# Attention scores as two accumulating products on halves of the array, and a maximum taken 512 columns at a time

### What does this kernel compute?

```python
attn = jnp.einsum('bhqd,bhkd->bhqk', q, k) * scale      # 4 x 16 heads, 2048 x 2048 scores each
attn = jax.nn.softmax(attn, axis=-1)
o = jnp.einsum('bhqk,bhkd->bhqd', attn, v)
out = jnp.einsum('bgc,oc->bgo', o.transpose(0, 2, 1, 3).reshape(B, G, C), Wp) + bp
```

### Which lines change?

A score product is cut in two of 48 and 50 rows, which accumulate into the same bank (the second has the rows of the maximum). Each stands on one half of the array (rows from 0 or from 64). The operands of the first part (qa, ka) are also those of the maximum, those of the second (qb, kb) are new; the rows moved by transfers stay as many. Scores 0 and 1 of a slot stand side by side, part by part; scores 2 and 3 each have two maximum products of 512 columns at their side. The maximum is reduced per bank: four reductions of 512 columns a slot instead of two of 1024. Scores have four banks, the maximum and the output product three single ones.

```diff
-    S_BANKS = 3
-    PRODUCT_AT, PRODUCT_EVERY = 9, 3
-    STATS_AFTER = 2
+    S_BANKS, O_BANK, W_BANK, W_BANKS = 4, 4, 5, 3
+    PRODUCTS = TB // 2
+    INVERT_AT, PRODUCT_AT, PRODUCT_EVERY = 6, 12, 2
+    STATS_AFTER = 1
...
-                wide = slots[c % 2].rearrange("p a n -> p (a n)")
+                bank = ps[:, W_BANK + c % W_BANKS, :]
                 step_filled.ready(dve, c)
                 if kind == "max":
-                    step_read.done(dve.tensor_reduce(halves[:, n % 2, index // 2, index % 2:index % 2 + 1], wide, AX_X, ALU.max))
+                    step_read.done(dve.tensor_reduce(pieces[:, n % 2, index // GB, index % GB:index % GB + 1], bank, AX_X, ALU.max))
...
-                if c >= 2:
-                    step_read.ready(pe, c - 2)
+                if c >= W_BANKS:
+                    step_read.ready(pe, c - W_BANKS)
                 if kind == "max":
...
-                    for q in range(2):
-                        a, key = 64 * q, (2 * half + q) * GN
-                        ins = pe.matmul(slot[:, q, :], qm[a:a + MROWS, n % RING, t * P:(t + 1) * P],
-                                        km[a:a + MROWS, n % RING, key:key + GN], start=True, stop=True)
+                    rows = slice(half, half + A_ROWS)
+                    ins = pe.matmul(bank, qa[rows, r, t * P:(t + 1) * P], ka[rows, r, key:key + GN], start=True, stop=True)
...
-                units_in.done(pe.matmul(ps[:, u % S_BANKS, :], ks[0:ROWS + 2, n % RING, t * P:(t + 1) * P],
-                                        qs[0:ROWS + 2, n % RING, q * GN:(q + 1) * GN], start=True, stop=True))
+                if part == 0:
+                    free_bank(u)
+                    rows, r = slice(half, half + A_ROWS), n % A_RING
+                    pe.matmul(to, ka[rows, r, keys], qa[rows, r, tokens], start=True, stop=False)
+                else:
+                    rows, r = slice(half, half + B_ROWS), n % B_RING
...
+                    units_in.done(pe.matmul(to, kb[rows, r, keys], qb[rows, r, tokens], start=False, stop=True))
...
             for g in range(SLOTS):
-                steps = WIDE[g]
-                for one in steps[0:1]:
-                    step(*one)
+                beside = [one for one in WIDE[g] if one[0] == "max"]
                 if g + 1 < SLOTS:
-                    for q in range(GB - 1):
-                        score(g + 1, q)
+                    for part in range(2):
+                        score(g + 1, 0, part, 0)
+                        score(g + 1, 1, part, 64)
+                for part in range(2):
+                    if g + 1 < SLOTS:
+                        score(g + 1, 2, part, 0)
+                    for one in beside[part:part + 1]:
+                        step(*one, half=64)
                 weigh(g)
-                if g + 1 < SLOTS:
-                    score(g + 1, GB - 1)
                 for n in TURNS[g]:
                     turn(n)
-                for one in steps[1:]:
-                    step(*one)
+                for part in range(2):
+                    if g + 1 < SLOTS:
+                        score(g + 1, 3, part, 0)
+                    for one in beside[2 + part:3 + part]:
+                        step(*one, half=64)
+                for one in WIDE[g]:
+                    if one[0] != "max":
+                        step(*one)
```

More of the change, by code:

```diff
@@ L1062, in attention1 @@
     SLOTS = HEADS * TB
[L1063 to L1068, removed]
+    A_ROWS, B_ROWS = 3 * HD, 3 * HD + 2
+    A_RING, B_RING = 3, 2
+    PIECES = GB * TB
+    AHEAD = 28
+    PROLOGUE = PIECES + AHEAD
     TOP_AFTER = 3
-    S_BANKS = 3
-    PRODUCT_AT, PRODUCT_EVERY = 9, 3
-    STATS_AFTER = 2
+    S_BANKS, O_BANK, W_BANK, W_BANKS = 4, 4, 5, 3
+    PRODUCTS = TB // 2
+    INVERT_AT, PRODUCT_AT, PRODUCT_EVERY = 6, 12, 2
+    STATS_AFTER = 1
     def plan():
         wide, turns, stats = ([[] for _ in range(SLOTS)] for _ in range(3))
[L1079 to L1082, removed]
+        for k in range(PROLOGUE, HEADS * PIECES):
+            wide[(k - PROLOGUE) // GB].append(("max", k // PIECES, k % PIECES))
+            if k % PIECES == PIECES - 1:
+                turns[(k - PROLOGUE) // GB + TOP_AFTER].append(k // PIECES)
         for b in range(B - 1):
-            for j in range(GB):
+            for j in range(PRODUCTS):
                 at = (b + 1) * H * TB + PRODUCT_AT + PRODUCT_EVERY * j
                 wide[at].append(("product", b, j))
[L1087 to L1090, removed]
+                for i in range(2):
+                    stats[at + STATS_AFTER + i].append(b * TB + j * 2 + i)
+        first = [("max", k // PIECES, k % PIECES) for k in range(PROLOGUE)]
+        last = [("product", B - 1, j) for j in range(PRODUCTS)]
         return first, wide, turns, stats, last
@@ L1096, in attention1 @@
     for g in range(SLOTS):
-        UNITS += [("score", g + 1, q) for q in range(GB) if g + 1 < SLOTS] + [("turn", n, 0) for n in TURNS[g]]
+        ahead = [("score", g + 1, q) for q in range(GB) if g + 1 < SLOTS]
+        UNITS += ahead[0:3] + [("turn", n, 0) for n in TURNS[g]] + ahead[3:4]
     UNIT = {unit: u for u, unit in enumerate(UNITS)}
@@ L1106, in attention1 @@
         bp_row, bp3 = sb("bp_row", [3, D]), sb("bp3", [3, B, D], BF16)
[L1107 to L1110, removed]
+        qa = sb("qa", [P, A_RING, N], BF16)
+        ka = sb("ka", [P, A_RING, N], BF16)
+        qb = sb("qb", [P, B_RING, N], BF16)
+        kb = sb("kb", [P, B_RING, N], BF16)
         vh = sb("vh", [P, 2, TB, 32])
-        halves = sb("halves", [P, 2, TB, 2])
+        pieces = sb("pieces", [P, 2, TB, GB])
         top = sb("top", [P, TB])
@@ L1127, in attention1 @@
                              "var_ready", "std_ready"))
-        s_loaded = [sem(f"s_loaded{r}") for r in range(RING)]
-        m_loaded = [sem(f"m_loaded{r}") for r in range(RING)]
+        a_loaded = [sem(f"a_loaded{r}") for r in range(A_RING)]
+        b_loaded = [sem(f"b_loaded{r}") for r in range(B_RING)]
         v_loaded = [sem(f"v_loaded{r}") for r in range(2)]
@@ L1134, in attention1 @@
         ps = core.ps
-        slots = [ps[:, a:a + 2, :] for a in (4, 6)]
         LOADS = 2
-        S_LOAD, M_LOAD = 6 * 16, 8 * 16
+        A_LOAD, B_LOAD, TOP_LOAD = 8 * 16, 8 * 16, 4 * 16
         block = ctx.enter_context(nc.Block())
@@ L1151, in load_v, with load_a @@
                              ).then_inc(v_loaded[n % 2], 16)
[L1153 to L1156, removed]
+            def load_a(n):
+                r, done = n % A_RING, a_loaded[n % A_RING]
+                if n >= A_RING:
+                    units_in.ready(sp, UNIT["score", (n - A_RING) * TB + TB - 1, GB - 1])
                 q, k = part(0, n), part(1, n)
[L1158 to L1168, removed]
-                q, k = part(0, n), part(1, n)
[L1170 to L1174, removed]
+                for at in (0, 64):
+                    sp.dma_start(qa[at:at + 32, r, :], q[0:2]).then_inc(done, 16)
+                    sp.dma_start(qa[at + 32:at + 48, r, :], q[0]).then_inc(done, 16)
+                    sp.dma_start(ka[at:at + 32, r, :], k[0:1].broadcast_to([2, HD, N])).then_inc(done, 16)
+                    sp.dma_start(ka[at + 32:at + 48, r, :], k[1]).then_inc(done, 16)
@@ new lines, in load_b @@
+            def load_b(n):
+                r, done = n % B_RING, b_loaded[n % B_RING]
+                if n >= B_RING:
+                    units_in.ready(sp, UNIT["score", (n - B_RING) * TB + TB - 1, GB - 1])
+                q, k = part(0, n), part(1, n)
+                for at in (2, 66):
+                    sp.dma_start(qb[at:at + 48, r, :], q[0:3]).then_inc(done, 16)
+                    for i in range(3):
+                        sp.dma_start(kb[at + i * HD:at + (i + 1) * HD, r, :], k[2 - i]).then_inc(done, 16)
@@ L1176, in load_top @@
             def load_top(n):
                 units_out.ready(sp, UNIT["turn", n, 0])
-                for i in range(2):
-                    sp.dma_start(qs[ROWS + i:ROWS + i + 1, n % RING, :].rearrange("a (t n) -> a t n", t=TB),
-                                 topT[i * TB:(i + 1) * TB, n % 2, :]).then_inc(top_in, 16)
+                if n >= B_RING:
+                    units_in.ready(sp, UNIT["score", (n - B_RING) * TB + TB - 1, GB - 1])
+                for at in (0, 64):
+                    for i in range(2):
+                        sp.dma_start(qb[at + i:at + i + 1, n % B_RING, :].rearrange("a (t n) -> a t n", t=TB),
+                                     topT[i * TB:(i + 1) * TB, n % 2, :]).then_inc(top_in, 16)
@@ L1197, in load_out @@
                 if n >= H:
-                    step_filled.ready(sp, NUMBER["product", n // H - 1, GB - 1])
+                    step_filled.ready(sp, NUMBER["product", n // H - 1, PRODUCTS - 1])
                 sp.dma_start(oT[at:at + HD, (n % H) // (H // C), :].rearrange("p (q t) -> p q t", q=GB), rows[0:HD]
@@ L1202, in load_out @@
```

(102 more changed lines are left out.)

### Where does the old version spend its time?

How to read it: one execution, slowest core, us unless ns; L and a number is a source line. 1 busy time by engine, 2 the same in 40 slices (tenths; PEclk the granted TensorE clock), 3 DMA queues, 4 the chain that set the end, 5 groups by cost and what they waited for, 6 DMA issues and landing times. The chain is left out here.

```text
span 4524.9 us, 62919 instructions
## 1 busy us (share of the span) xinstructions
PE 4094.1 (90%) x21308; PEld 1452.5 (32%) x21308; DVE 3719.4 (82%) x4679; ACT 2948.2 (65%) x5625; POOL 541.0 (12%) x624
## 2 busy tenths in 40 slices
PE   7776568879999999999999999999999997599998
PEld 4544224512222222222223222223222222255555
DVE  7676784588888888888887888887888882899998
ACT  3443555637888876888886888886888885333333
POOL 1222333300000000000000000000000000133332
PEclk9888668979999999999999999999999999799999
DMA  3000003511111211111111121111121210000000
GB/s 113 1 0 0 0 0 133 181 44 51 55 50 54 55 52 43 54 53 53 54 50 43 53 54 53 54 53 46 49 55 50 53 48 15 23 15 15 14 14 16
DMA packets 260697, 205.65 MB, mean 45 GB/s; under 512 B 169403, under 2 KB 221377, under 8 KB 259396
## 3 DMA queue, kind: packets, MB, share of 16 engines
q1 hardware_dynamic: 260420, 202.16, 15.4%
HBM read 142.32 MB, written 59.24 MB: 45 GB/s over the span
## 5 line engine op out<-in xcount | busy, mean ns | idle before, releaser
L1241 DVE TENSOR_REDUCE a_halves<-ps 128x1 f32<-128x1024 f32 x2048 | 2414.3, 1217 | 309.0 <-PE ps L1351 305.0
L1328 ACT ACTIVATE a_prob<-ps 128x512 f32<-128x512 f32 x4096 | 2215.2, 599 | 557.6 <-PE ps L1375 557.6
L1375 PE MATMUL ps<-a_qs,a_ks 98*128 98x512 bf16 x4096 | 1262.9, 385 | 16.1 <-ACT a_prob L1328 5.9
L1393 PE MATMUL ps<-a_prob,a_vh 128*32 128x512 f32 x8192 | 1092.7, 605 | 0.7 <-ACT a_prob L1328 0.7
L1375 PEld LDWEIGHTS ps<-a_qs,a_ks 98*128 98x128 bf16 x4096 | 323.9, 97 | 1301.7 <-ACT a_prob L1328 938.0
L1351 PE MATMUL ps<-a_km,a_qm 48*128 48x512 bf16 x4096 | 666.3, 389 | 78.2 <-DVE a_halves L1241 51.6
L1708 PE MATMUL ps<-f_w_gu,f_xT 128*128 128x512 f32 (+1 forms) x768 | 334.3, 572 | 32.4 <-ACT f_xT L1553 32.4
L1351 PEld LDWEIGHTS ps<-a_km,a_qm 48*128 48x128 bf16 x4096 | 183.6, 93 | 456.1 <-issue 217.4
L1290 POOL CAST a_top_hi<-a_top 128x16 bf16<-128x16 f32 x64 | 12.7, 198 | 2509.6 <-DVE a_top L1244 2509.6
L1393 PEld LDWEIGHTS ps<-a_prob,a_vh 128*32 128x32 f32 x8192 | 161.2, 108 | 418.1 <-issue 415.6
L1572 ACT ACTIVATE f_hT<-ps 128x512 f32<-128x512 f32 x64 | 38.2, 597 | 287.4 <-PE ps L1719 287.4
(11 more groups left out here) (199 smaller groups left out, 3532.3 us busy)
## 6 DMA issues: line engine op xcount, KB each, us to landing
qk_parts<-p_parts SPq DMA_DIRECT2D x64, 384.0 KB, 2.9
a_qm<-qk_parts SPq DMA_DIRECT2D x128, 128.0 KB
a_km<-qk_parts SPq DMA_DIRECT2D x128, 128.0 KB
o_rows<-a_o_raw SPq DMA_DIRECT2D x64, 256.0 KB, 11.5
a_qs<-qk_parts SPq DMA_DIRECT2D x64, 192.0 KB
a_ks<-qk_parts SPq DMA_DIRECT2D x64, 192.0 KB
x<-in_L_attn_x SPq DMA_DIRECT2D x4, 2048.0 KB, 14.8
v_rows<-p_v SPq DMA_DIRECT2D x16, 512.0 KB, 3.8
```

The costliest lines, as they stand in the source:

```text
L1241: step_read.done(dve.tensor_reduce(halves[:, n % 2, index // 2, index % 2:index % 2 + 1], wide, AX_X, ALU.max))
L1328: units_out.done(act.activation(prob[:, g % 2, q, :], ps[:, u % S_BANKS, :], ACT.Exp, scale=0.25))
L1375: units_in.done(pe.matmul(ps[:, u % S_BANKS, :], ks[0:ROWS + 2, n % RING, t * P:(t + 1) * P], qs[0:ROWS + 2, n % RING, q * GN:(q + 1) * GN ...
L1393: ins = pe.matmul(ps[32 * q:32 * q + 32, 3, :], vh[:, n % 2, t, :], prob[:, t % 2, q, :], start=(t == 0), stop=(t == TB - 1))
```

### How long did it take before?

| what | before |
|---|---|
| time, median of 3 runs | 4521.84 us (4520.92 to 4523.11) |
| profiled execution: time, span | 4526.76 us, 4524.9 us |
| TensorE matmul busy (PE) | 4094.1 us, 90% |
| VectorE busy (DVE) | 3719.4 us, 82% |
| ScalarE busy (ACT) | 2948.2 us, 65% |
| ScalarE exponentials, L1328 | 4096 of 599 ns, idle before them 557.6 us, released by L1375 |
| PE idle before scores L1375, weighing L1393, maximum L1351 | 16.1 us, 0.7 us, 78.2 us |
| granted TensorE clock from 1000 to 3750 us | 1.00 of full speed |

### What was expected?

TensorE was taken to bound the attention: 2.41 us a slot plus about 0.1 us of waiting for banks leaves 2.5 instead of 2.61 us, so 1024 x 0.1 = 100 us saved and 4425 us, range 4340 to 4540 us.

### Did it help?

Change in run time: +4.6%.

| what | before | after |
|---|---|---|
| time, median | 4522.48 us (4520.92 to 4527.08, 4 runs) | 4729.52 us (4722.72 to 4734.02, 4 runs) |
| ratio, 95% interval | | 1.0456 [1.0442, 1.047] |
| profiled execution: time, span | 4526.76 us, 4524.9 us | 4731.35 us, 4729.5 us |
| PE matmul busy | 4094.1 us, 90% | 4131.4 us, 87% |
| DVE busy | 3719.4 us, 82% | 3868.6 us, 82% |

What follows compares the result with a forecast made beforehand.

Steps and rivals of the forecast that it cites:

- a change between full-array and half-array products: On TensorE in the attention, each change of product shape costs about 0.10 us; four a slot before, two after.
- the halves run side by side: On TensorE, six passes of 0.22 us replace four scores and two maximum pairs; 2.41 us a slot, 205 us saved alone.
- a reduction of 512 columns: On VectorE, each maximum reduction takes 0.57 to 0.68 us, probably 0.60; four are 2.4 us a slot.
- a way to the other side: VectorE's four reductions take 0.68 us each, 2.73 us a slot, kernel near 4645 us; slower overall had chance 0.17.
- a product beside score 2 waits: On TensorE, the second product there waits for the reduction of the first beside the previous slot's score 3; about 0.1 us a slot.
- the 2.5 us of the sum: An attention slot after the change, TensorE's 2.41 us with about 0.1 us of waiting; 1024 x 0.1 = 100 us saved.
- The step that failed: On VectorE, single sums, reciprocals and statistics come on top of 2.4 us of reductions a slot; no size given.

### Why was the prediction wrong?

The forecast was 4425 us, in a range of 4340 to 4540, so about 100 us faster; the kernel took 4729.52 us, 207 us more than the kernel before.

The main cause of the slower time: in 58 of the 64 heads VectorE stands before the reciprocal of the softmax sums, because the sums, which are stored to memory with the head's output and loaded back, come about 4 us too late. These waits are 248.7 us, against 23.7 us in the kernel before. TensorE runs out of banks behind them and its granted clock then falls to half for several microseconds. The head takes 46.9 us (median) instead of the 43.3 of the kernel before, although an undisturbed slot fell from 2.61 to 2.50 us. It was shown in two ways. With a fourth buffer for the operands that scores and maximum share, and otherwise only two scratch tiles put elsewhere to make room for it, the wait went, the clock was 1.00 instead of 0.94 and the kernel took 4366.23 us, 363 us less: 218 us of TensorE's standing and 148 us of its slower work were gone. And the kernel before, with its reciprocal put two slots earlier so that it had to wait, took 4986.86 us in one run, 464 us more, with the clock at 0.93 to 0.95.

Point by point:

- That a change between full-array and half-array products costs about 0.10 us, that a slot has four and keeps two, and that the halves run side by side: right. Six pairs of half-array products start 0.22 us apart, the step from the last of them into the weighing is 2001.06 - 2000.74 = 0.32 us, and a slot fell from 2.61 to 2.50 us. The Trainium skill, TensorEngine Tiling (Array Packing), Key Properties, says that changing the tiling mode, other than the tile alone, drains TensorE; these steps agree with it.
- That a reduction of 512 columns would take 0.60 us of VectorE's time: right. Four in a row take 2.48 us on the timeline, and (2.48 - 0.68) / 3 = 0.60. The prediction named a way to the other side, reductions that do not overlap and a kernel at 4645 us. They do overlap, so this was not what made the kernel slower; that its time was the closer one is luck.
- That a product beside score 2 waits about 0.1 us for its bank: right in place, 0.08 us in size. A slot came out at the 2.5 us of the sum. Where the disturbance was taken away, the kernel took 4366.23 us beside 4526.70 for the kernel before, 160 us less where 100 were forecast, and inside the forecast range. The slots account for 1024 x 0.11 = 113 us of this, an estimate from one slot of each kernel; most of the rest is TensorE's wait for banks of the maximum, which was 51.6 us in the kernel before and 1.0 us here. The sum had no term for that wait.
- The step that failed: reciprocals were counted only as work that comes "on top" of VectorE's 2.4 us a slot, and each does work for just 0.25 us. That the reciprocal must wait for a transfer, and when that transfer can start, was put at nothing without a reason. The runs showed about 4 us of waiting in a head in its place. There was no slack to begin with: in the kernel before, the reciprocal already waits up to 1.0 us for the same sums. The change shares the maximum's operands with the scores, and so their eight loads no longer go out early: seventeen loads instead of seven stand between the end of a head and the store that the sums depend on. The request for the sums went from 15.8 to 22.7 us after the first of these loads, 6.8 us later. The reciprocal was moved by two slots, 5.0 us, but the shorter slots took part of that, and VectorE comes to it only 3.5 us later (21.4 instead of 17.9 us after that load).
- Also not in the sum: what a stand of TensorE costs after it is over. In one head that was looked at closely TensorE stood 3.22 us, but the two slots around the stand took 11.03 us where undisturbed ones take 5.00; the other 2.8 us went to work at the lower clock. Over the whole kernel the split is the one above, 218 us of standing and 148 us of slower work.

With the reciprocal moved three slots later alone, the kernel took 4424.99 us, and with the store and the sums put ahead of the loads alone 4407.53 us. Both took the wait away and both brought in a smaller one, in one head of eight, where GpSimd normalises late (48.8 and 30.6 us of TensorE's waiting).

### What carries over to other kernels?

When two uses begin to share a buffer, ask when it now comes free: the later of the two uses sets when its loads start, and one queue that issues in order makes everything behind them late, even a small store of something else. Before a sum over busy times, list the instructions of the critical engines that wait for a transfer, and how much slack each has now; one with none is a term of its own as soon as the head gets shorter or the queue fuller. And a stand of TensorE costs more than its length where the granted clock falls after it.

### What was not expected of the hardware?

- The granted clock. After the change, in the head between 1989 and 2036 us, it fell to 0.5, 1.2 GHz, in a stand that began at about 1986.6, and was back at 1.00, 2.4 GHz, in the window from 1996, about 6 us after TensorE had gone on at 1989.85; a weighing took 1.93 us in between instead of 1.06. The Trainium skill, TensorE: Matmul & The Clock Gate, Part 1, puts it so: "the default state is throttled, and activity releases the throttle." The trace agrees: the clock fell while TensorE stood and came back while it worked.
- The issue of a transfer. The store of 256 KB took 11.17 us to issue behind seventeen loads and 0.34 us ahead of them, and in that second order another, 8 KB, store behind the loads took 5.42 us. The issue time in the profile is thus not a cost of the transfer alone; it changes with what the queue has in front. How much each load in front adds was not measured: behind the seven loads of the kernel before the same store took 9.70 us.
